# A graph kernel with counted adjacency: new order of the opening, and a pair's sums behind the next pair's first counting step

### Which function is being tuned?

```python
h = jnp.maximum(_layernorm(x, axis=-1), 0.0)
x = x + _L0_gnn_ref(h, edge_index, ...)   # two convolutions: relu((h + segment_sum(h[src], dst)) @ Wa + ba) @ Wb + bb
h = jnp.maximum(_layernorm(x, axis=-1), 0.0)
x = x + _L1_gnn_ref(h, edge_index, ...)   # messages mlp3(h[source]), segment_sum over destination, mlp3 of [h, z]
return x
```

### Which lines change?

In the opening ScalarE's first instruction is now a `Sqrt` that waits only for constants, and the layer norm's root runs directly behind the squares' sums. VectorE inverts and scales six of seven pieces before it makes the first one-hot tiles. TensorE and ScalarE split the features in a new order, most of it ahead of the first pair's counts. GpSimd's two tag operations stand ahead of its gathers. From pair 2 on (the last pair excepted), the thirds of the sums stand behind counting steps 0, 1 to 3, and 4 to 6; before, they stood behind steps 0 to 2, 3 and 4, and 5 and 6. Pair 1 keeps the former order.

```diff
-TURNS = [(0, 3), (3, 5), (5, 7)]
+TURNS = [(0, 1), (1, 4), (4, 7)]
+SECOND_TURNS = [(0, 3), (3, 5), (5, 7)]
...
# GpSimd
+                pool.wait_ge(tags, 3)
+                for t in range(2):
+                    nc.gpsimd.tensor_scalar(parts65[:, :, t, F], tag_parts[:, t, :], 1 / SMALLEST, None, ALU.mult).then_inc(tags, 1)
...
                 gather_rows(3, *SPANS[3])
-                pool.wait_ge(tags, 3)
-                for t in range(2):
-                    nc.gpsimd.tensor_scalar(parts65[:, :, t, F], tag_parts[:, t, :], 1 / SMALLEST, None, ALU.mult).then_inc(tags, 1)
...
# VectorE
                 for q in range(4):
                     norm_squares(q)
+                norm_invert()
+                for q in range(PIECES - 1):
+                    norm_scale(q)
                 chunk_hots(0, 0, GROUP)
                 lane_hots(0, 0)
                 find_starts(*SPANS[1])
-                norm_invert()
-                for q in range(PIECES):
-                    norm_scale(q)
+                norm_scale(PIECES - 1)
...
# ScalarE
+                act.wait_ge(consts, 4)
+                nc.scalar.activation(key_bytes[:, 0, 0, 0:1], ones_w[:, 0:1], ACT.Sqrt)
                 act.wait_ge(halves_ready, 1)
-                nc.scalar.activation(key_bytes[:, 0, 0, 0:1], node_half[:, 0:1], ACT.Sign)
                 compare_rows(0)
                 for q, w in enumerate(shares):
                     act.wait_ge(centred, q + 1)
                     nc.scalar.activation(tmp[:, w, :], h64[:, w, :], ACT.Square).then_inc(squared, 1)
+                act.wait_ge(squares_summed, 4)
+                nc.scalar.activation(stats[:, 3, :], stats[:, 2, :], ACT.Sqrt, bias=eps[:, 0:1], scale=SMALLEST ** 2 / F).then_inc(rooted, 1)
                 act.wait_ge(consts, 9)
                 take_bytes(0)
                 take_distances(0)
+                round0(0)
                 copy_first_keys(0)
                 compare_rows(1)
-                act.wait_ge(squares_summed, 4)
-                nc.scalar.activation(stats[:, 3, :], stats[:, 2, :], ACT.Sqrt, bias=eps[:, 0:1], scale=SMALLEST ** 2 / F).then_inc(rooted, 1)
-                copy_first(0, 2)
-                round0(0)
                 round0(1)
+                round1(0)
                 round0(2)
-                round1(0)
-                round0(3)
                 round1(1)
                 round2(0)
+                copy_first(0, 2)
+                round2(1)
+                round0(3)
+                round1(2)
                 compare_rows(2)
-                round2(1)
+                round1(3)
+                round2(2)
                 round0(4)
+                round2(3)
                 take_bytes(1)
                 take_distances(1)
                 copy_first(2, 4)
                 copy_first_keys(1)
...
# TensorE
-                count_first(0, 2)
                 take_first(0)
                 take_first(1)
                 take_second(0)
+                count_first(0, 2)
                 take_second(1)
                 take_first(2)
                 take_first(3)
+                take_second(2)
+                take_second(3)
                 count_first(2, 4)
                 pe.wait_ge(copied, 4)
                 turn_keys(1, first_keys[1]).then_inc(first_turned, 1)
-                take_second(2)
-                take_second(3)
-                count_first(4, 6)
                 take_first(4)
                 take_first(5)
-                turn_keys(2, first_keys[2]).then_inc(first_turned, 1)
                 take_second(4)
                 take_second(5)
                 take_first(6)
+                count_first(4, 6)
                 take_second(6)
+                turn_keys(2, first_keys[2]).then_inc(first_turned, 1)
                 count_first(6, steps(0))
                 for u in range(1, NU):
-                    for i, (lo, hi) in enumerate(TURNS if u < NU - 1 else LAST_TURNS):
+                    for i, (lo, hi) in enumerate(SECOND_TURNS if u == 1 else TURNS if u < NU - 1 else LAST_TURNS):
                         third = 2 * NW * i // len(TURNS), 2 * NW * (i + 1) // len(TURNS)
                         for k in range(lo, hi):
                             count(u, k)
                         use(u - 1, *third)
```

More of the change, by code:

```diff
@@ L565, in _ @@
                 copy_first_keys(1)
-                round1(2)
                 round0(5)
-                round1(3)
-                round2(2)
-                round2(3)
+                round1(4)
+                round1(5)
+                round2(4)
+                round0(6)
+                round2(5)
+                seed(1)
+                round1(6)
                 copy_first(4, 6)
+                round2(6)
                 take_bytes(2)
                 take_distances(2)
-                round0(6)
-                round1(4)
                 copy_first_keys(2)
-                round1(5)
-                round2(4)
                 compare_rows(3)
[L580 to L583, removed]
                 copy_first(6, steps(0))
```

### What does the profiler show before the change?

How to read it: one execution, slowest core, us unless ns; L and a number is a source line. 1 busy time by engine, 2 the same in 40 slices (tenths; PEclk the granted TensorE clock), 3 DMA queues, 4 the chain that set the end, 5 groups by cost and what they waited for, 6 DMA issues and landing times.

```text
span 901.6 us, 25393 instructions
## 1 busy us (share of the span) xinstructions
PE 853.3 (95%) x11292; PEld 700.0 (78%) x11292; DVE 677.3 (75%) x665; ACT 519.0 (58%) x726; POOL 420.8 (47%) x282
## 2 busy tenths in 40 slices
PE   0589989999999999899999999999999999999998
PEld 0269989999999999687777777777778866777776
DVE  7899999999999994673665455565545777777785
ACT  2787676777666663554555455545455655555544
POOL 5798888889875000416355235511010144444532
PEclk9999999999999999999999999999999999999999
DMA  3025544454434433324443443443432567788774
GB/s 114 19 87 157 159 137 133 136 158 156 123 112 152 146 125 127 128 79 127 142 119 106 127 121 121 123 132 98 138 97 82 161 193 220 231 236 242 231 219 112
DMA packets 81856, 126.85 MB, mean 141 GB/s; under 512 B 10160, under 2 KB 58544, under 8 KB 81616
## 3 DMA queue, kind: packets, MB, share of 16 engines
q1 hardware_dynamic: 78608, 121.98, 44.9%
q0 software_dynamic: 3136, 3.22, 1.7%
HBM read 84.22 MB, written 40.94 MB: 139 GB/s over the span
## 4 chain that ended last, share of the span: by engine, by line
PE 54%; DVE 2%; POOL 1%; ACT 1%; issue 1%; DMA 1%; POOLq 0%; DVEq 0%; ACTq 0%
PE net_ps_hi L1420 16%; PE net_ps_lo L1420 15%; PE net_ps_lo L1440 7%; PE net_ps_hi L1440 6%; PE net_ps_mt L1365 5%; PE net_ps_ft L1365 2%; PE net_ps_check L1458 1%; POOL net_wide L905 1%; PE net_ps_hi L1365 1%; DMA net_raw<-edge_counts 1%; PE net_ps_lo L1365 1%; PE net_ps_mt L1470 1%; DVE net_wide L905 0%; ACT net_wide L1237 0%; DVE net_first L1029 0%
## 5 line engine op out<-in xcount | busy, mean ns | idle before, releaser
L1420 PE MATMUL net_ps_hi<-net_wide,net_first 128*128 128x512 f32 (+2 forms) x637 | 246.7, 390 | 0.0
L1420 PE MATMUL net_ps_lo<-net_wide,net_first 128*128 128x512 f32 (+2 forms) x637 | 238.8, 378 | 0.0
L1237 ACT ACTIVATE net_wide<-net_raw 128x3584 fp32r<-128x3584 uint8 (+2 forms) x64 | 193.5, 3024 | 77.3 <-PE net_ps_lo L1420 47.0
L905 DVE CAST net_wide<-net_raw 128x3584 fp32r<-128x3584 uint8 (+2 forms) x90 | 203.6, 2270 | 39.2 <-PE net_ps_lo L1440 14.6
L344 DVE TENSOR_TENSOR build_hot_lo<-build_grid_lo,build_keys_t 128x4096 bf16<-128x4096 bf16 x98 | 222.7, 2279 | 0.0
L650 PE MATMUL build_ps_out<-build_parts_row,build_cnts 128*128 128x194 bf16 x2401 | 213.8, 248 | 0.1
L491 ACT ACTIVATE build_cnts<-build_ps_cnt 128x980 uint16<-128x980 f32 (+2 forms) x173 | 151.6, 910 | 84.1 <-PE build_ps_cnt L634 84.1
L650 PEld LDWEIGHTS build_ps_out<-build_parts_row,build_cnts 128*128 128x128 fp8e4 x2401 | 197.2, 98 | 3.1 <-issue 0.3
L275 POOL DMA_INDIRECT edges<-in_edges,build_start_i x49 | 134.2, 2739 | 29.5 <-DVE build_start_i L339 17.6
L1420 PEld LDWEIGHTS net_ps_hi<-net_wide,net_first 128*128 128x128 f32 x637 | 119.7, 188 | 28.0 <-issue 7.5
L1420 PEld LDWEIGHTS net_ps_lo<-net_wide,net_first 128*128 128x128 f32 x637 | 119.9, 188 | 23.0 <-issue 2.6
(11 more groups left out here) (198 smaller groups left out, 745.3 us busy)
## 6 DMA issues: line engine op xcount, KB each, us to landing
net_raw<-edge_counts SPq DMA_DIRECT2D x154, 448.0 KB, 3.8
edge_counts<-build_cnts SPq DMA_DIRECT2D x168, 224.0 KB
net_raw<-edge_counts SPq DMA_DIRECT2D x14, 336.0 KB, 3.2
net_raw<-edge_counts SPq DMA_DIRECT2D x14, 224.0 KB, 2.6
xres<-in_x SPq DMA_DIRECT2D x1, 1568.0 KB, 6.8
out<-xres SPq DMA_DIRECT2D x11, 128.0 KB, 4.2
build_rows<-in_dst_rows,build_row_i POOLq DMA_INDIRECT x49
edges<-in_edges,build_start_i POOLq DMA_INDIRECT x49, 4.9
```

Source lines behind the costliest of these rows:

```text
L905: return issue(expanded[e % WIDE_RING][:, 0:n, :, :].rearrange("p w a d -> p (w a d)"), raw[e % RAW_RING][:, 0:n, :, :].rearrange("p w a d ...
L1237: expand(act, lambda to, x: nc.scalar.activation(to, x, ACT.Identity), e).then_inc(grown["act"], 1)
L1420: last = nc.tensor.matmul(ps[(b + 1) % 2][:, 0:n * P], first[:, c, lo:lo + H], expanded[e % WIDE_RING][:, 0:n, k, :], start=(c == 0), stop ...
```

### How fast was the old version?

| | us |
|---|---|
| time before, median of 3 | 905.52 (903.2 to 906.35) |
| the profiled execution's own time | 903.44 |
| its span | 901.6 |
| PE busy / DVE busy / ACT busy / POOL busy | 853.3 / 677.3 / 519.0 / 420.8 |

### Faster or slower?

Change in run time: +2.3%.

The kernel after the change takes 925.85 us (median, 923.13 to 928.68), the kernel before 905.51 us (903.1 to 906.35). The ratio is 1.0228, with a 95% interval of 1.0209 to 1.0247: 20.3 us slower.

A forecast was written before the change was run, and what follows sets the result against it. The prediction took VectorE to bound the build before the change and TensorE after it. It summed 905.5 - 2 (opening) + 11.5 (pairs) = 915 and forecast 914.5 us, range 905 to 921.

The forecast's parts named there:

- the strongest case for a faster kernel: Build: the stall stays within TensorE's slack, VectorE bounds at 12.9 us, 903 us; faster by over 0.3% had chance 0.12.
- TensorE's slack of 0.4 us: Middle of the build: TensorE's wait for a one-hot tile in each pair of about 12.9 us, where VectorE bounds.
- the pairs' term: Build, pairs 2 to 22: 21 pairs at 0.55 us more each, +11.5 us.
- The new round: TensorE's time a pair after the change: 12.5 us plus about 1.0 us standing before step 3's key transposition, 13.5 us.
- The old round: A pair's time in the build before the change, at VectorE's pace: about 12.9 us.
- The opening's term: Opening: VectorE inverts and scales while the first keys come; 2 us of gain counted, not 3.
- VectorE's hole of 3.23 us: Opening: a 3.23 us gap on VectorE before the change, which the new opening was to take out.

### Why was the prediction right in direction and too small in size?

**The main cause.** TensorE counts each pair of windows in seven steps, 0 to 6, and transposes the next keys at the head of step 3. Under the new turns (the places at which the thirds of the sums stand between the counting steps) it comes to this transposition right behind counting steps 1 and 2, and ScalarE finishes these keys (it computes the edges' distances for them) only behind its copy of step 1's counts. TensorE therefore stood 21 times for 1.16 us on average, 24.3 us in all. With the computation of the distances moved one step earlier on ScalarE, and the new turns kept, all 21 waits vanished and the kernel took 904.35 us instead of 925.85. The new turns alone, without the new opening, took 927.78 us against 905.27.

**The direction and the mechanism were right.** The prediction read from the order of the two engines' queues that a stall would arise at the head of step 3 in each pair that turns keys, that running late behind VectorE could not hide it, and that TensorE would bound the build in VectorE's place. The waits show each of these. What the prediction named as the strongest case for a faster kernel, a stall that stays within TensorE's slack of 0.4 us, did not come true: the stall was three times that.

**The step that failed is the size of the pairs' term: 11.5 us for 21 pairs, where a pair cost 1.03 us more and not 0.55.** The prediction added it to 905.5 us, took 2 us off for the opening, came to 915 and forecast 914.5 us, with 921 as its upper end; the kernel took 925.85. The miss has two halves of about equal size.
- The new round was put at 12.5 + 1.0 = 13.5 us; it is 13.76. The 12.5 was right: with the stall removed it measured 12.54. The stall was 1.16, not 1.0. ScalarE's copy of step 1 and its distances take what the prediction read for them, 0.97 and 0.57 us (measured 0.99 and 0.57), but from TensorE's last matmul of step 1 to the copy, and from the distances back to TensorE, more passes than was allowed for: the 80 matmuls of steps 1 and 2 started at 207.95, so step 1 was done at about 208.53 (half of 1.17), and the transposition began at 210.29, 1.76 us later, against the 1.6 of the prediction. Step 2 covered about 0.59 of it. The last 0.06 of the 13.76 us (12.54 and 1.16 make 13.70) stay unexplained.
- The old round was put at 12.9 us, 12.95 in the sum, from the middle of the build. Over 20 pairs it was 12.73 on average. That TensorE goes at VectorE's pace, with 0.4 us of slack, holds only from about 200 us on. TensorE came out of the opening behind VectorE, which waited 2.06 us for its sums at 67.91 us. It made this up with rounds of 12.32 us (72.12 to 84.44, from one key transposition to the next) without idle time, against VectorE's 12.8 to 12.9. There no slack of 0.4 us could soften the stall. The page before shows it in the busy time from 150 to 200 us: TensorE worked for 49.88 of these 50 us, and the prediction read only the stretch behind it (48.43). At the end of the build VectorE's own round also fell, from 12.88 to 12.74 us.

The halves add up: 0.26 + 0.22 = 0.48 us a pair, times 21 is 10 us, which is the greater part of the distance between the predicted 914.5 us and the measured 925.85. The two transpositions of the kernel before that give the early round:

```profile
72.12 0.27 PE L609 MATMUL build_ps_cnt<-build_minus_b,build_key_bytes 128*128 128x256 bf16 x1
...
84.44 0.27 PE L609 MATMUL build_ps_cnt<-build_minus_b,build_key_bytes 128*128 128x256 bf16 x1
```

**The same account from the waits.** With the turns alone, TensorE waited 24.4 us for keys; the 6.1 us that it had waited for one-hot tiles and copies of counts before (3.8 + 2.3) vanished in exchange. That leaves 18.3 us of the 22.5 measured. Most of the other 4.2 us stands in the rounds too: the 21 rounds from the transposition of pair 1 to that of pair 22 took 288.9 us with the turns alone and 267.3 us before, and without the listed waits 264.5 and 261.2 us, 12.60 and 12.44 a round. Why a round without waits is 0.16 us longer in the new order was not tested.

**The opening's term, 2 us of gain, came out in number for the whole change, and partly by luck:** the whole change took 1.9 us less than the new turns alone, a difference near the limit of what the runs can tell. But the prediction took the gain from VectorE's hole of 3.23 us, and in the same sum it let TensorE bound the build. What lasted was TensorE's own lead: it came to the transposition of pair 1 1.70 us earlier with the new opening and to that of pair 22 1.73 us earlier. With the former turns kept, the new opening showed no difference that can be measured (903.92 us against 905.27, ratio 1.0002, interval 0.9981 to 1.0023). In that profile VectorE's lead of 2.04 us was gone by 122 us: it waited 2.4 us longer for TensorE's sums in two places. TensorE had been slowed at the second pair, where it started 2.4 us earlier but, after standing for 2.5 us and with a granted clock of 0.50, took 1.2 us longer for the same 184 matmuls (4.04 against 2.88); later both kernels waited for gathered rows that came no earlier. This last part was read, not tested.

### What carries over to other kernels?

When work is moved from between two steps of an in-order engine, look for what that work was covering, not only for what it waited on. Here 2.9 us of sums hid a round trip of 1.8 us from TensorE to ScalarE and back, which no list of waits of the kernel before could show, since it cost nothing there. Here this round trip, once uncovered, was paid in each of 21 pairs, and VectorE's lead did not absorb it; if the new order is wanted, move the other end of the hand-over as well, as moving the two instructions of the distances did here (925.85 to 904.35 us). And take a loop's pace from its first and last pass, not from one pass in the middle: TensorE's early rounds took 12.3 us, the middle ones 12.9, and by these rates a stall of the same length costs more in the early ones.

### What did the runs show of the hardware?

- TensorE's clock was low behind a stretch in which TensorE mostly stood. After 2.52 us and 0.73 us of standing, the 184 counting matmuls of the second pair took 3.77 us at a granted clock of 0.56 (51.70 to 55.40 us). With the former turns on the same new opening the same two gaps came ahead of them, and they took 4.04 us at 0.50. On the old opening, with either turns, TensorE stood for at most 1.11 us at a time in the 4 us ahead of them, and they took 2.88 us at 1.00. That the gaps caused the lower clock is read from these four profiles; no run changed the gaps alone.
- ScalarE's first function set how often it loaded its table. With a root as the first function one load of 1.28 us served sign, square, identity and root alike, and the kernel has no other; with a sign first a second load of 1.28 us stood at 26.78 us.
- A lag of TensorE behind VectorE was worked off slowly. With the distances computed earlier, TensorE came to its key transposition of pair 1 at 62.75 us, 4.0 us later than in the whole change (58.79). Its rounds were then mostly 12.53 to 12.57 us against VectorE's 12.88, a gain of 0.34 us a pair, and they took on VectorE's pace only from about 252 us on (12.85 and 12.89 us). The kernel took 904.35 us all the same, against 905.27 before the change.
